# A sparse graph layer: the end reordered, words opened before lists, the last gathers issued before tile 6's norms

### What does this kernel compute?

```python
Wh = h @ W.T
norms = jnp.linalg.norm(Wh, axis=1, keepdims=True)
sim = Wh @ Wh.T / (norms * norms.T + EPS)
mask = (adj > 0) | jnp.eye(N, dtype=bool)
sim_masked = jnp.where(mask, sim, -jnp.inf)
alpha = jax.nn.softmax(sim_masked, axis=1)
x = _layernorm(x + alpha @ Wh, axis=-1)
```

### What was edited?

- `on_act`: all squares of tile 6 on ScalarE; in tile 8 the two pairs change engines.
- `z` has 8 slots instead of 3, so `mean` waits for no store; `mean` is split into `join` and `moments`.
- Tile 7's products go to `words_ps` and tile 8's to `st_ps`.
- For tiles 6 to 8 GpSimd only adds and takes the power; VectorE does the multiplication and the addition of the norms.
- GpSimd issues the gathers of tile 8 before tile 6's norms.
- TensorE opens the next tile's words and packs one chunk before `lists`; in iteration 7 `with_rows` goes before `project`, and `prefix` of tile 8 before `dots` and the sum of tile 5; the sum of tile 6 moves from iteration 8 to iteration 9, behind the turns of tile 8.
- The flag is reduced earlier; TensorE reads it before its last `accumulate`.
- The last pair's squares are taken by ScalarE from PSUM.

```diff
 def on_act(pair):
     t = max(u for u in range(TILES) if POFF[u] <= pair)
-    return (pair - POFF[t]) % 2 == 0
+    if t == TILES - 3:
+        return True
+    return ((pair - POFF[t]) % 2 == 0) != (t == TILES - 1)
...
-        z = sb("z", [P, 3, D], F32)
+        z = sb("z", [P, GROUPS, D], F32)
...
-        st_of = [st_ps] * (TILES - 1) + [words_ps]
+        st_of = [st_ps] * (TILES - 2) + [words_ps, st_ps]
...
                 then(pool.tensor_tensor(n_col[:, js], ss[:, js], cf_sb[:, C_TINY:C_TINY + 1].broadcast_to([P, CAP[t]]), ALU.add))
+                if t >= TILES - 3:
+                    pool.tensor_tensor(n_col[:, js], n_col[:, js], half[:, 0:CAP[t]], ALU.pow).then_inc(n_ready, 1)
+                    return
...
             for t in range(TILES + 1):
+                if t == TILES - 1:
+                    normalise(GROUPS - 5)
                 if t < TILES:
                     gather(t)
+                if t == TILES - 1:
+                    col_norms(t - 2)
...
-                if t >= 5:
+                if 5 <= t < TILES - 1:
                     normalise(group(t - 4))
-                if t >= 1:
+                if t >= TILES - 1:
+                    normalise(GROUPS - 4 + t - (TILES - 1))
+
+                if t >= 1 and t != TILES - 2:
                     col_norms(t - 1)
-            normalise(GROUPS - 3)
             normalise(GROUPS - 2)
             normalise(GROUPS - 1)
...
             def similarities(t):
                 js = slice(OFF[t], OFF[t + 1])
                 dve.wait_ge(n_ready, t + 1)
+                if t >= TILES - 3:
+                    then(dve.tensor_tensor(n_col[:, js], n_col[:, js], edge_n[:, js], ALU.mult))
+                    then(dve.tensor_scalar(n_col[:, js], n_col[:, js], EPS_SIM, None, ALU.add))
+                then(dve.reciprocal(sims[:, js], n_col[:, js]))
                 dve.wait_ge(dots_done, t + 1)
-                then(dve.reciprocal(sims[:, js], n_col[:, js]))
...
-                if t >= 2:
+                if 2 <= t < TILES - 1:
                     similarities(t - 2)
...
+            overflow_of_words()
+            products(TILES - 2, 0)
+            similarities(TILES - 3)
             spread(TILES - 3)
-            products(TILES - 2, 0)
             more_squares(TILES - 2)
             mix(GROUPS - 3)
             similarities(TILES - 2)
...
-            spread(TILES - 2)
-            normalise(GROUPS - 5)
-            normalise(GROUPS - 4)
-            last_squares()
-            products(TILES - 1, 0)
...
-            with_own(GROUPS - 2)
-            similarities(TILES - 1)
-            spread(TILES - 1)
-            mean(GROUPS - 2)
-            normalise(GROUPS - 3)
-            with_own(GROUPS - 1)
-            mean(GROUPS - 1)
             dve.wait_ge(overT_done, 1)
...
             dve.sem_inc(general_known, 1)
+            normalise(GROUPS - 5)
+            normalise(GROUPS - 4)
+            more_squares(TILES - 1)
+            spread(TILES - 2)
+            products(TILES - 1, 0)
+            with_own(GROUPS - 2)
+            join(GROUPS - 2)
+            similarities(TILES - 1)
+            spread(TILES - 1)
+            moments(GROUPS - 2)
+            normalise(GROUPS - 3)
+            with_own(GROUPS - 1)
+            mean(GROUPS - 1)
             normalise(GROUPS - 2)
             normalise(GROUPS - 1)
...
-            def save_last():
+            def last_squares():
...
                 for b in range(n):
+                    i = squares_before(p - 1, True) + b
                     act.wait_ge(v_last_done, b + 1)
+                    wait(act, ss_act, i - 1)
+                    act.activation(squares_out[:, i % 2, :], last_ps[b][:, 0:D], ACT.Square, accum_out=ss[:, j + b:j + b + 1]).then_inc(ss_act, 1)
                     act.activation(v_slot(j + b)[:, 0:D], last_ps[b][:, 0:D], ACT.Copy).then_inc(v_saved, 1)
...
-                if t < TILES - 1:
-                    wait(pe, sim_ready, t)
+                if t == TILES - 2:
+                    pe.wait_ge(words_used, TILES)
                 else:
-                    pe.wait_ge(words_used, TILES)
+                    wait(pe, sim_ready, min(t, TILES - 2))
...
-                if t < TILES:
-                    lists(t)
                 if mine:
                     begin_words(t + 1)
                 pack_next()
+                if t < TILES:
+                    lists(t)
                 pack_next()
                 pack_next()
                 if t > 1:
                     turn(*pairs[0])
                     turn(*pairs[1])
                 pack_next()
+                if t == TILES - 2:
+                    with_rows(u, 0)
+                if t == TILES:
+                    accumulate(TILES - 3)
+                    over_turned()
                 if t > 1:
                     project(*pairs[0])
...
                 if t == TILES:
                     project_last()
-                with_rows(u, 0)
+                if t != TILES - 2:
+                    with_rows(u, 0)
...
+                if t == TILES - 2:
+                    prefix(t + 1)
+                    dots(u)
-                if t >= 2:
+                if t >= 2 and t != TILES - 1:
                     accumulate(t - 2)
+                if t == TILES - 2:
+                    continue
...
-            pe.wait_ge(over_ready, 1)
-            pe.matmul(sel_ps[0:1, 0:P], over[:, 0:1], ident, start=True, stop=True).then_inc(overT_done, 1)
+            general_now = is_general(pe)
             accumulate(TILES - 1)
-            general_now = is_general(pe)
```

More of the change, by code:

```diff
@@ L394, in squares_before @@
         def squares_before(pair, parity):
-            last = pair == len(EVERY_PAIR) - 1
-            return sum(n for i, (_, _, n) in enumerate(EVERY_PAIR[:pair + 1 - last]) if on_act(i) == parity) + last
+            return sum(n for i, (_, _, n) in enumerate(EVERY_PAIR[:pair + 1]) if on_act(i) == parity)
         def norms_to(t):
@@ L440, in store @@
                 sp.wait_ge(z_ready, g + 1)
-                sp.dma_start(out[g * P:(g + 1) * P, :], z[:, g % 3, :]).then_inc(stored[g % 3], 16)
+                sp.dma_start(out[g * P:(g + 1) * P, :], z[:, g, :]).then_inc(stored[g % 3], 16)
             load_chunk(0)
@@ L526, in normalise @@
                     return
-                pool.tensor_scalar(z[:, g % 3, :], z[:, g % 3, :], mv[:, g, 0:1], rstd[:, g:g + 1], ALU.subtract, ALU.mult).then_inc(z_ready, 1)
+                pool.tensor_scalar(z[:, g, :], z[:, g, :], mv[:, g, 0:1], rstd[:, g:g + 1], ALU.subtract, ALU.mult).then_inc(z_ready, 1)
             pool.wait_ge(xT_saved, KD)
@@ L731, in squares @@
                     dve.sem_inc(ss_dve, 1)
[L733 to L739, removed]
             def more_squares(t):
@@ L761, in with_own, with join @@
                 dve.scalar_tensor_tensor(mixed[:, :], v_own[:, g, :], e, agg_ps[:, 0:D + 1], ALU.mult, ALU.add).then_inc(mixed_ready, 1)
-            def mean(g):
+            def join(g):
                 dve.wait_ge(mixed_ready, g + 1)
@@ L767, in mean, with moments @@
                 then(dve.reciprocal(den[:, g:g + 1], mixed[:, D:D + 1]))
-                wait(dve, stored[g % 3], 16 * (g // 3))
-                then(dve.scalar_tensor_tensor(z[:, g % 3, :], mixed[:, 0:D], den[:, g:g + 1], x_sb[:, g, 0:D], ALU.mult, ALU.add))
-                then(dve.bn_stats(stats[:, :], z[:, g % 3, :]))
+                then(dve.scalar_tensor_tensor(z[:, g, :], mixed[:, 0:D], den[:, g:g + 1], x_sb[:, g, 0:D], ALU.mult, ALU.add))
+            def moments(g):
+                then(dve.bn_stats(stats[:, :], z[:, g, :]))
                 dve.bn_aggr(mv[:, g, :], stats[:, :]).then_inc(var_ready, 1)
+            def mean(g):
+                join(g)
+                moments(g)
             def mix(g):
@@ L780, in normalise @@
                 dve.wait_ge(z_ready, g)
-                dve.tensor_scalar(z[:, g % 3, :], z[:, g % 3, :], mv[:, g, 0:1], rstd[:, g:g + 1], ALU.subtract, ALU.mult).then_inc(z_ready, 1)
+                dve.tensor_scalar(z[:, g, :], z[:, g, :], mv[:, g, 0:1], rstd[:, g:g + 1], ALU.subtract, ALU.mult).then_inc(z_ready, 1)
             dve.memset(lanes[:, :, :], 0.0)
@@ L823, in _, with overflow_of_words @@
                     products(u, 1)
+            once = CAND_AT[1]
+            def overflow_of_words():
+                dve.tensor_reduce(flags[:, 0:1], cand_all[:, once:ALL_CANDS].rearrange("p (w r) -> p w r", r=8)[:, :, 7], AX.X, ALU.max)
+                dve.tensor_reduce(flags[:, 1:2], cands(cand_all, HEAVY).rearrange("p (w r) -> p w r", r=16)[:, :, 15], AX.X, ALU.max)
+                dve.tensor_copy(flags[:, 3:3 + TILES], deg[:, :])
+                dve.tensor_copy(flags[:, 3 + TILES:3 + 2 * TILES], last[:, :])
+                then(dve.tensor_reduce(flags[:, 2:3], left_all[:, :], AX.X, ALU.max))
+                then(dve.tensor_tensor(flags[:, :], flags[:, :], cf_sb[:, C_BOUND:C_BOUND + 3 + 2 * TILES], ALU.subtract))
```

(17 more changed lines are left out.)

### What does the profiler show before the change?

The page is one execution under the profiler, slowest core; times in us unless marked ns, Lnnn a source line. Parts: engine busy times, 40 slices in busy tenths (PEclk is TensorE's granted clock), DMA queues, the critical chain, the costliest instruction groups (busy, mean ns, idle before and its releaser), DMA issues.

```text
span 181.5 us, 3618 instructions; the slowest of 8 cores (176.3 to 181.5 us)
## 1 busy us (share of the span) xinstructions
PE 133.8 (74%) x1168; PEld 96.3 (53%) x1168; DVE 114.4 (63%) x513; ACT 109.2 (60%) x167; POOL 74.3 (41%) x116
## 2 busy tenths in 40 slices
PE   0059994696999699549998995797897697769300
PEld 0048843355587496229776754564764565547100
DVE  6389630752699925094735968478678668744780
ACT  3214983878297795484798699369967632436100
POOL 2000347202600277807400762770781780773530
PEclk9999997569699957955899697559659659999955
DMA  4994999999997899999987899799799220020102
GB/s 153 253 272 144 341 266 323 292 286 293 259 314 228 298 289 275 331 304 293 282 266 245 253 277 287 227 323 319 256 318 354 70 69 29 24 69 2 58 31 70
DMA packets 9374, 41.01 MB, mean 226 GB/s; under 512 B 1623, under 2 KB 3934, under 8 KB 5766
## 3 DMA queue, kind: packets, MB, share of 16 engines
q1 hardware_dynamic: 7382, 36.40, 62.8%
q0 software_dynamic: 1968, 4.33, 9.8%
HBM read 40.73 MB, written 1.05 MB: 230 GB/s over the span
## 4 chain that ended last, share of the span: by engine, by line
DMA 44%; PE 17%; DVE 16%; ACT 7%; issue 7%; another core or an unknown queue 3%; POOL 3%; DVEq 0%; SPq 0%; POOLq 0%; ACTq 0%
DMA adj_sb<-adj 40%; PE v L1212 7%; ACT mask L931 5%; PE words_ps L1130 3%; PE t L1159 3%; DMA adj_sb<-adj_h 2%; DMA gathered_mem<-x,idx 2%; DVE squares_out L730 1%; POOL gathered_mem L502 1%; DVE cand_all L609 1%; PE st_ps L1188 1%; PE v L1274 1%; DVE words_left L614 1%; DVE z L769 1%
## 5 line engine op out<-in xcount | busy, mean ns | idle before, releaser
L931 ACT ACTIVATE mask<-adj_sb,minus_half 128x2048 bf16<-128x2048 int32 (+2 forms) x33 | 63.6, 1941 | 9.4 <-DMA adj_sb<-adj 6.8
L502 POOL DMA_INDIRECT gathered_mem<-x,idx x41 | 42.3, 1033 | 23.7 <-DVE idx L697 11.0
L1212 PE MATMUL v<-wT_sb,gT 128*128 128x256 f32 x156 | 48.8, 466 | 0.3 <-ACT gT L973 0.3
L1212 PEld LDWEIGHTS v<-wT_sb,gT 128*128 128x128 f32 x156 | 34.5, 233 | 7.7 <-issue 1.8
L609 DVE MAX8 cand_all<-words_ps 128x8 f32<-128x64 f32 x64 | 9.2, 217 | 22.1 <-PE words_ps L1130 13.7
L512 POOL TENSOR_TENSOR n_col<-ss,cf_sb 128x4 f32<-128x4 f32 (+2 forms) x9 | 1.8, 197 | 49.4 <-DVEq L731 45.6
L983 ACT ACTIVATE gathered_mem<-v 128x512 f32<-128x512 f32 (+1 forms) x22 | 11.6, 543 | 17.1 <-PE v L1212 10.7
L1130 PE MATMUL words_ps<-packw,mask 128*128 128x8 bf16 x520 | 16.6, 167 | 7.1 <-ACT mask L931 5.9
L1130 PEld LDWEIGHTS words_ps<-packw,mask 128*128 128x128 bf16 x520 | 15.2, 99 | 9.5 <-ACT mask L931 7.8
L1159 PE MATMUL t<-cf_sb,gathered_mem 128*128 128x128 f32 x82 | 16.1, 336 | 3.8 <-DMA gathered_mem<-x,idx 3.8
L973 ACT ACTIVATE gT<-t 128x512 f32<-128x512 f32 (+1 forms) x21 | 11.8, 580 | 10.8 <-PE t L1159 10.5
(11 more groups left out here) (147 smaller groups left out, 222.0 us busy)
## 6 DMA issues: line engine op xcount, KB each, us to landing
adj_sb<-adj SPq DMA_DIRECT2D x28, 1024.0 KB
adj_sb<-adj SPq DMA_DIRECT2D x4, 896.0 KB
x_sb<-xown SPq DMA_DIRECT2D x2, 512.0 KB, 9.7
out<-z SPq DMA_DIRECT2D x8, 128.0 KB, 1.7
gathered_mem<-x,idx POOLq DMA_INDIRECT x41, 8.0
adj_sb<-adj_h SPq DMA_DIRECT2D x1, 512.0 KB
cf_sb<-cf SPq DMA_DIRECT2D x1, 469.0 KB
w_sb<-w SPq DMA_DIRECT2D x1, 256.0 KB, 6.9
```

Of the source, the lines that this page charges most:

```text
L502: pool.indirect_dma_start(out=x_slot(j), out_offset=None, in_=x, in_offset=bass.IndirectOffsetOnAxis(ap=idx[:, j:j + 1].bitcast(U32), axis=0),
L931: act.activation(to, of, ACT.Sign, bias=minus_half[:, :]).then_inc(converted, 1)
L1212: at = pe.matmul(v_ps[p % 2][:, b * D:(b + 1) * D], gT[:, p % 2, b * D + h * P:b * D + (h + 1) * P], wT_sb[:, h, :], start=(h == 0), stop= ...
```

### How fast was the old version?

| what | value |
|---|---|
| median of 3 runs | 182.72 us (182.05 to 185.0) |
| the profiled execution's own time | 183.26 us |
| span of its slowest core (core 1) | 181.5 us |
| spans of the 8 cores | 176.3 to 181.5 us |
| busy PE / PEld / DVE / ACT / POOL | 74 / 53 / 63 / 60 / 41% of the span |
| chain that ended last | DMA 44%, PE 17%, DVE 16%, ACT 7%, issue 7%, POOL 3% |
| last adjacency chunk lands | 141.64 us |

### Did it help?

The edit cost 1.8% of the run time.

The changed kernel took 185.85 us (median of 4 runs, 185.3 to 190.9) against 182.92 us before (4 runs, 182.05 to 185.0). The ratio is 1.0185, 95% interval 1.0119 to 1.0251: slower, outside the forecast range; whether by more than 2% the interval leaves open. Ratios leave out executions in which one of the chip's two dies (cores 0 to 3 and 4 to 7) ran disturbed, medians and ranges hold them, and a profile disturbed on the second die is read on cores 0 to 3. The profiled execution took 186.01 us with a span of 184.1 us on its slowest cores (0 and 3); before, 183.26 us and 181.5 us.

A forecast was written before the change was run, and what follows sets the result against it. The adjacency stream bounds the kernel until about 142 us, then the last tile's serial chain; gathers 1.9 us earlier are mostly handed back through tile 6's norms, leaving a few tenths from packing: 182.2 us, range 180.6 to 183.6.

The forecast's parts named there:

- projection of tile 8 at 163.6 us: TensorE, last tile: projection starts near 163.6 us, against 163.50 us before, because tile 6's sum over edges must run first.
- the last own mix at 173.4 us: End of last tile: one square goes to ScalarE, VectorE takes other work; last own mix near 173.4 us, before 173.41 us.
- Earlier places and gathers: Last tile's chain: first gather near 154.5 us instead of 156.45, 1.9 us earlier; fourth issued by 159.5 instead of 161.4 us.
- The prefix matmul: TensorE, tile 8: it started at 151.67 us, 0.7 us after the projections it could follow directly; that delay goes.
- The squares taken from VectorE: VectorE, ahead of tile 8's places: tile 6's two squares with read-outs, about 1.0 us, go from there.
- Norms behind the gathers: GpSimd, tile 6: sum and power (1.05 us) end near 161.0 us; VectorE steps, exponent and spreading about 1.5 us later.
- The projections at their old length: TensorE, tile 8: no longer projections foreseen; start near 163.6 us (163.50 before), last own mix near 173.4 us as before.
- The rival named for slower: Tile 6's sum a further 1 us late, holding the projection: about 183.8 us; no own chance, slower by over 2% 0.03.

### Why was the prediction wrong?

The main cause: with the gathers of the last tile issued first, GpSimd takes tile 6's norms only behind the four gathers' issue (about 5.0 us), so tile 6's exponent comes 2.2 us after the fourth gather was issued instead of 4.1 us before it (157.32 against 161.42 us on core 1 of before). That exponent stands ahead of other tiles' work in the orders of ScalarE and VectorE, and the stretch from the gathers to the last normalisation grew from 15.5 to 18.9 us. The prediction saw the exponent come late, but let it cost no more than what the earlier gathers gain (projection of tile 8 at 163.6 us, against 163.50 us before, and the last own mix at 173.4 us in both), because it followed the exponent only through TensorE's order; this is the step that failed. Putting the norms ahead of the gathers again, with everything else as changed, brought it to 16.3 us and the kernel from 185.85 to 181.89 us, a ratio of 0.996 (0.990 to 1.002) to before, while the first gather followed the places as closely as with the gathers first (0.81 us).

Point by point:

- Earlier places and gathers, estimated at 1.9 us: the size came near, the parts did not, so that part of it was luck. From the last conversion to the end of the gathers' issue 1.6 us were saved (17.98 to 16.42 us, medians; 0.97 us between the slowest cores). The prefix matmul, counted as 0.7 us earlier, started 1.36 us behind the VectorE step that it waits for, against 0.80 us before (medians). The squares taken from VectorE, counted as 1.0 us, shortened the way from this matmul to the places by 0.5 us (3.37 to 2.86 us), as VectorE waits there for another matmul, beside which half of their time had passed. The first gather came 1.41 us behind the places before, when GpSimd was still at tile 6's norms, and 0.81 us after. The order on GpSimd did not do this: with the norms put first again it was 0.81 us as well, as all of tile 6's squares are then on ScalarE and the norms are over before the gather could start. The 0.5 us that remain lie ahead of the prefix matmul, where cores of one kernel differ by 2 to 3 us; no run shows their cause.
- Norms behind the gathers, exponent and spreading about 1.5 us after 161.0 us: right to within half a microsecond (on core 0 the power ended at 161.53 us, the exponent came at 162.38 us and the spreading ended at 162.90 us).
- The projection of tile 8 at 163.6 us, held by tile 6's sum on TensorE: here the failed step shows first. It came at 165.02 us on core 0, 4.86 us after the gathers' issue on every core, though tile 6's sum was over at 163.65 us, as forecast: the copies of tile 8's turned rows held it. ScalarE had been idle for 7.70 us in front of the exponent, and both copies and squares of tile 7 and the copies of tile 8's turned rows stood behind it. With the exponent moved behind the first of those last copies, the projection came 3.9 us after the issue, and the stretch from the gathers to the last normalisation took 17.1 us instead of 18.9 us. The Trainium skill, page PSUM — Partial Sum Buffer, section Engine vs sequencer instructions, says that the queues of ScalarE, VectorE and GpSimd are strictly first in, first out; the trace agrees: tile 7's first projection ended at 156.23 us, and its copy began at 162.49 us, right behind the exponent.
- The projections at their old length: wrong as well. TensorE idled between the turns and through 164 to 165 us, its clock fell to 0.50 of full (1.2 instead of 2.4 GHz), and the projections took 6.25 us instead of 3.73. The Trainium skill, page TensorE: Matmul & The Clock Gate, Part 1, names an idle array as what lowers the clock to this level; filling the idle time with matmuls kept the clock at 1.00, which agrees. But this miss was not the main loss: with the clock kept up through the projections the kernel still took 185.59 us. It may have cost up to 0.6 us on the slowest cores, going by the cores of after whose projections took 6.0 and 6.7 us.
- The last own mix at 173.4 us as before, from a count of VectorE's work: the count left out that VectorE's order waits for ScalarE too, and through this the late exponent set the end. VectorE's squares of tile 7 need copies that stand behind the exponent; they began 4.4 us after the gathers' issue on every core, and the rest of its order follows, so that tile 8's squares began 9.7 us after it, 0.4 us after their data was there. With the clock kept up their data was there 2.2 us ahead, and they began at the same 9.7 us. The last own mix of after came at 176.15 us on core 0.
- The rival named for slower, tile 6's sum a further 1 us late because the gathers' issue is not earlier, at 183.8 us: the gathers were earlier, and the sum was on time (over at 163.65 us).

What stays open: with the norms first the tail is still 0.8 us longer than before (16.33 against 15.54 us), and the gathers came 1.35 us earlier (17.98 to 16.63 us, medians), and yet the time shows no gain clear of its interval. The exponent still came 3.1 us later there than before, measured from the gathers: the norms were over at 153.30 us, but VectorE took them only at 157.54 us (core 5), behind the flag's reductions and tile 7's products, which the change put ahead of them. How much of the 0.8 us is this, how much tile 6's sum ahead of the projection and how much VectorE's added work was not taken apart. Opening the words ahead of the lists was not run by itself; the last conversion ended at 140.2 us before and 140.9 us after (means over 8 cores), and at 140.0 us in the run with the norms first, so no effect of it shows there.

### What carries over to other kernels?

When an operation is moved later, list what stands behind its consumers in the program order of every engine, not only what needs its result: the tail grew by 3.4 us behind one late exponent of 0.2 us, and 1.85 us of that came back when copies of other tiles no longer stood behind it. Moving an issue ahead gains nothing where the thing it passes is over before the issue could start anyway, so look for the wait that remains in front of it. And a half clock on one engine costs only what no other queue hides: try it by keeping that engine busy, and look at the clock up to the last instruction.

### What was not expected of the hardware?

Matmuls with no use kept TensorE's granted clock at 1.00 and shortened the real projections of tile 8 from 6.25 to 3.72 us, yet the end came no earlier (from the gathers' issue to the last normalisation 18.92 us without them and 19.22 us with them). VectorE's queue, started by the same late exponent, reached tile 8's squares 9.7 us after that issue in both; their data was there after 9.3 and 7.5 us. And the clock fell later, when TensorE idled behind the projections of the last tile: on core 5 it was busy 0.00 us from 171 to 173 us, the clock was 0.50 from 172 us on, and tile 8's sum took 1.08 instead of 0.64 us.
